# A mask bias for cross-attention scores: one row in bfloat16 where 128 rows in float32r were summed

**Profiler page.** How to read it: one execution, slowest core, us unless ns; L and a number is a source line. 1 busy time by engine, 2 the same in 40 slices (tenths; PEclk the granted TensorE clock), 3 DMA queues, 4 the chain that set the end, 5 groups by cost and what they waited for, 6 DMA issues and landing times. The chain is left out here.

```text
span 966.6 us, 15553 instructions
## 1 busy us (share of the span) xinstructions
PE 853.4 (88%) x5190; PEld 732.1 (76%) x5191; DVE 559.8 (58%) x1586; ACT 436.7 (45%) x1103; POOL 260.6 (27%) x450
## 2 busy tenths in 40 slices
PE   5999999999999999997889999896615999999990
PEld 4788889889898889996668778685314888888870
DVE  5677666665666666665676767675793323323325
ACT  3676565665565656663543343431621232232220
POOL 1323323323233232331020202112212344344330
PEclk9999999999999999999999999999756999999995
DMA  8001000000000000002354444242960111111118
GB/s 304 1 1 70 34 2 1 1 1 2 1 1 2 23 1 1 1 1 68 94 123 87 87 88 85 55 90 61 383 200 22 55 49 49 54 52 46 54 39 266
DMA packets 45069, 61.70 MB, mean 64 GB/s; under 512 B 2960, under 2 KB 35856, under 8 KB 44880
## 3 DMA queue, kind: packets, MB, share of 16 engines
q1 hardware_dynamic: 39152, 48.58, 18.0%
q0 software_dynamic: 3744, 10.23, 3.4%
q10 hardware_dynamic: 2112, 2.10, 0.7%
HBM read 34.81 MB, written 9.31 MB: 46 GB/s over the span
## 5 line engine op out<-in xcount | busy, mean ns | idle before, releaser
L302 POOL TENSOR_TENSOR prob<-prob,rinv 128x128 f32<-128x128 f32 (+1 forms) x256 | 124.2, 506 | 306.2 <-DVE rinv L394 304.0
L365 DVE TENSOR_TENSOR pT_lo<-bank_t,pT_hi 128x384 fp32r<-128x384 f32 x128 | 70.5, 550 | 98.0 <-ACT pT_hi L317 98.0
L317 ACT ACTIVATE pT_hi<-bank_t 128x384 fp32r<-128x384 f32 x128 | 62.8, 490 | 114.3 <-PE bank_t L507 114.3
L328 ACT ACTIVATE prob<-masked,negmax 128x128 f32<-128x128 f32 (+1 forms) x256 | 114.0, 454 | 0.0
L1510 DVE TENSOR_TENSOR f_xT_lo<-bank_o,f_xT_hi 128x256 fp32r<-128x256 f32 x39 | 16.6, 425 | 128.0 <-ACT f_xT_hi L1357 78.7
L427 DVE CUSTOM_DVE_ANT_0 masked<-bank_s,causal 128x128 f32<-128x128 f32 (+1 forms) x256 | 80.2, 350 | 9.2 <-PE bank_s L40 9.2
L38 PE MATMUL bank_s<-kT_hi,qT_hi 128*128 128x128 f32 (+1 forms) x256 | 80.9, 316 | 0.0
L783 POOL TENSOR_TENSOR b_prob<-b_prob,b_rinv 128x1024 f32<-128x1024 f32 x16 | 30.5, 1903 | 170.9 <-DVE b_rinv L880 170.9
L38 PE MATMUL bank_y<-WprojT_hi,oT_hi 128*128 128x256 f32 x256 | 72.0, 281 | 3.2 <-DVE oT_lo L365 3.2
L1655 PE MATMUL bank_y<-f_Wo,f_interT 128*128 x312 | 73.9, 380 | 0.8 <-ACT f_interT L1352 0.8
L40 PE MATMUL bank_y<-WprojT_hi,oT_lo 128*128 128x256 f32 x256 | 71.6, 280 | 0.0
(11 more groups left out here) (338 smaller groups left out, 2406.5 us busy)
## 6 DMA issues: line engine op xcount, KB each, us to landing
b_VW_hi<-b_VWs_hi SPq DMA_DIRECT2D x16, 512.0 KB, 6.7
b_VW_lo<-b_VWs_lo SPq DMA_DIRECT2D x16, 512.0 KB, 9.3
f_W_lo<-in_L_ffn_w_kernel_dram SPq DMA_DIRECT2D x16, 512.0 KB, 9.7
f_Wo<-in_L_ffn_wo_kernel_dram SPq DMA_DIRECT2D x8, 512.0 KB, 9.3
stage<-n_L_attn_weight_qkv_dram SPq DMA_DIRECT2D x5, 512.0 KB, 7.7
WqT<-in_L_xattn_Wq_dram SPq DMA_DIRECT2D x1, 2048.0 KB, 7.5
b_wo<-in_L_xattn_Wo_dram SPq DMA_DIRECT2D x1, 2048.0 KB, 9.4
xn_rows<-f_xn SPq DMA_DIRECT2D x4, 512.0 KB, 9.2
```

Of the source, the lines that this page charges most:

```text
L302: pool.tensor_tensor(prob[:, u % 3, a:b], prob[:, u % 3, a:b], rinv[:, u % 4, i:i + 1].to_broadcast([P, b - a]), ALU.mult)\
L317: act.activation(dst.hi, src, ACT.Copy).then_inc(half[n], 1)
L328: act.activation(prob[:, u % 3, a:b], masked[:, u % 2, a:b], ACT.Exp, scale=-1.0, bias=negmax[:, u % 4, i:i + 1], accum_out=rowsum[:, u % ...
L365: dve.tensor_tensor(dst.lo, src, dst.hi.bitcast(F32), ALU.subtract).then_inc(free[n], 1)
```

**Starting point.**

| | before |
|---|---|
| median of 3 runs | 968.56 us (968.35 to 969.27) |
| the profiled execution | 968.35 us, span 966.6 us |
| TensorE matmul (PE) busy over the span | 853.4 us (88%) |
| VectorE (DVE) | 559.8 us (58%) |
| ScalarE (ACT) | 436.7 us (45%) |
| GpSimd (POOL) | 260.6 us (27%) |
| cross-attention in the trace | about 453 to 665 us |
| matmuls of the mask bias (L995) | 32, of 394 to 398 ns each as recorded |

**Reference program.**

```python
q = (text_hidden @ Wq).reshape(B, T_text, N_HEADS, HEAD_DIM).transpose(0, 2, 1, 3)
k = (vision_tokens @ Wk)...; v = (vision_tokens @ Wv)...      # repeated over the groups
scores = jnp.einsum('bhtd,bhsd->bhts', q, k) / scale
scores = jnp.where(vision_mask[:, None, None, :], scores, -jnp.inf)
attn = jnp.nan_to_num(jax.nn.softmax(scores, axis=-1), nan=0.0)
out = jnp.einsum('bhts,bhsd->bhtd', attn, v)
return out.transpose(0, 2, 1, 3).reshape(B, T_text, N_HEADS * HEAD_DIM) @ Wo

x = x + _L0_attn_ref(_layernorm(x, axis=-1), ...)
x = x + _L0_xattn_ref(_layernorm(x, axis=-1), ctx_1024, mask_BxS2_bf1, ...)
x = x + _L0_ffn_ref(_layernorm(x, axis=-1), ...)
```

**Modification.** The bias is built on one partition in bfloat16 (`bias_bf`, 1 x 512) from a one-partition copy of the mask, and the matmul that adds it contracts over one row, with a stationary row of 128 ones in bfloat16, in place of 128 rows of 1/128 in float32r. The bias has the same shape in the free dimension (8 heads x 64 positions by a broadcast). ScalarE's conversion of the 1/128 matrix is gone. On VectorE a 1 x 512 conversion of the mask is added ahead of the masking of the context, and the bias is made right behind it and not after the statistics of the layer norm. TensorE now waits for the bias and the ones ahead of its first fill, not ahead of its first scores.

```diff
+        mask_bf = sb("mask_bf", [1, PAIRS * KP], BF16)
+        bias_bf = sb("bias_bf", [1, PAIRS * KP], BF16)
+        ones_bf = sb("ones_bf", [1, P], BF16)
         keep = sb("keep", [P, PAIRS * KP])
-        bias = sb("bias", [P, PAIRS * KP], F32R)
-        share = sb("share", [P, P])
-        share_r = sb("share_r", [P, P], F32R)
...
-                pool.memset(share[:], 1.0 / P).then_inc(consts, 1)
+                pool.memset(ones_bf[:], 1.0).then_inc(consts, 1)
...
-                act.wait_ge(consts, 2)
-                act.activation(share_r[:], share[:], ACT.Copy).then_inc(share_ready, 1)
...
                 dve.tensor_copy(keep[:], keep_u8[:]).then_inc(mask_ready, 1)
-                dve.wait_ge(mask_ready, 1)
+                dve.tensor_copy(mask_bf[:], keep_u8[0:1, :]).then_inc(mask_ready, 1)
+                dve.wait_ge(mask_ready, 2)
                 dve.tensor_tensor(ctxT[:], ctxT[:], keep[:], ALU.mult).then_inc(ctx_masked, 1)
+                dve.tensor_scalar(bias_bf[:], mask_bf[:], -1.0, -NEG, ALU.add, ALU.mult).then_inc(mask_ready, 1)
                 layer_norm_stats(0)
                 mean_and_variance(0)
-                dve.tensor_scalar(bias[:], keep[:], -1.0, -NEG, ALU.add, ALU.mult).then_inc(mask_ready, 1)
...
                 def scores(p, t):
-                    if (p, t) == (0, 0):
-                        pe.wait_ge(mask_ready, 2)
-                        pe.wait_ge(share_ready, 1)
...
-                        masked = bias[:, at:at + S2].unsqueeze(1).to_broadcast([P, NH // 2, S2])
-                        pe.matmul(bank[n][:].rearrange("p (h s) -> p h s", s=S2), share_r[:], masked,
+                        bias = bias_bf[:, at:at + S2].unsqueeze(1).to_broadcast([1, NH // 2, S2])
+                        pe.matmul(bank[n][:].rearrange("p (h s) -> p h s", s=S2), ones_bf[:, :], bias,
                                   start=False, stop=True, skip_group_check=True).then_inc(full[n], 1)
...
+                pe.wait_ge(mask_ready, 3)
+                pe.wait_ge(consts, 2)
                 pe.wait_ge(ctx_masked, 1)
                 for name in start:
                     fill(name)
```

More of the change, by code:

```diff
@@ L669, in cross_attention @@
         consts = sem("consts")
-        mask_ready, share_ready = sem("mask_ready"), sem("share_ready")
+        mask_ready = sem("mask_ready")
         ctx_masked = sem("ctx_masked")
```

**After the run.** The edit cost 0.65% of the run time.

The changed kernel takes 975.09 us (median; 972.92 to 977.61) beside 968.64 us before (968.17 to 969.27). The ratio is 1.0065, with a 95% interval of 1.0046 to 1.0084: slower by 4.5 to 8.1 us.

A forecast was written before the change was run, and what follows sets the result against it. The prediction took TensorE to set the pace for most of the time. To 968.6 us it added 2 us for broken overlap and 0.5 us for the start, about 971.1 us, with a range of 968.2 to 976.0 us.

The forecast's parts named there:

- TensorE sets the pace for most of the stage: In cross-attention, TensorE is busy 73.84 of 84.00 us and 96.57 of 105.00 us, with VectorE next.
- One row streams no faster than 128: At the 32 bias matmuls, one row streams the same 512 columns, so they gain next to nothing.
- The broken overlap: Around the 32 one-row bias matmuls, the weight load before, behind or both may no longer hide; entered as 2 us.
- The start: Ahead of TensorE's first fill, the added VectorE conversion and the bias take some 0.9 us, of which 0.5 us survives.
- The other side: At the bias matmuls, overlap unbroken and VectorE's scores sooner, hiding the start: 968 us, no change; chance 0.40 within 0.2%.

**Why the prediction was right in direction and too small in size.**

- **The main cause.** The change makes the kernel 6.4 us slower (975.09 beside 968.64 us) because each of the 32 bias matmuls contracts over one row amid matmuls of 128, and TensorE's weight loads stop hiding under the stream at the step in and the step out. The three start-to-start distances around a bias matmul, from the matmul ahead of it to the second one behind it, grow by 0.28 us (from 0.69 or 0.70 to 0.97 or 0.98 us at the first of each tile's two). With the row count alone reduced to one, in float32r, the kernel took 980.48 us; with the type alone changed to bfloat16 on 128 rows, 969.34 us, a ratio of 1.0001; with 96 rows in bfloat16 968.67 us and with 64 rows 974.87 us (one execution each). The page "TensorEngine Tiling (Array Packing)" of the Trainium skill, section Key Properties, states: "Changing tiling mode (not just tile) drains the TensorE"; its section Available Configurations has forms of 128, 64 and 32 rows. The traces fit this, as 96 rows run beside 128 at no cost and 64 and 1 rows do not, but no run shows which form a matmul took. That the row count does it is shown. How the 0.28 us divide between exposed loads and a drained array is not: they equal the two loads (0.09 and 0.19 us), but they appear as 0.10, 0.08 and 0.10 us.
- **TensorE sets the pace for most of the stage: right.** Of some 9.0 us added to its work 6.8 us arrived at the end of cross-attention; TensorE's own waits shrank by 2.0 us.
- **One row streams no faster than 128: right.** Two one-row matmuls side by side start 0.22 us apart, those of 128 rows 0.23 us.
- **The broken overlap, entered as 2 us: the step that failed.** The prediction named the mechanism and priced exposed loads at 6.1 us for one at each site and 12.2 us for both, and then took a third of the single exposure, on no row. The overlap breaks at every site and on both sides: 0.10 us up to the bias matmul, 0.08 us from it to the next, and 0.10 us from that to the one behind, 9.0 us over 32. It is below 12.2 us because the load of ones in bfloat16 takes 0.09 us and not 0.19; with one row in float32r, where that load takes 0.18 us, the sum is 12.5 us. Of the 9.0 us 6.8 us reached the end of the part, 4.8 us more than was entered. The prediction also left open whether rows or type would do it. Only the rows do.
- **The start, entered as 0.5 us: wrong, it is worth nothing.** TensorE's first fill moved by 0.56 us, with the added conversion at 0.40 us and the bias at 0.27 us, but the values' fill had waited 0.29 us for its weights, the fill behind it was on time, and the first scores began at 475.37 us with and without the change. With the old order of the start put back, and one bfloat16 row kept, the ratio to the kernel before was 1.0065, the same as with the change.
- **The other side, no change at 968 us: it did not come.** It needed an unbroken overlap. VectorE's waits for the bias matmuls rose, from 19.4 to 25.7 us.

The total of 971.1 us was thus 4.0 us short, with the measured time inside the stated range of 968.2 to 976.0 us.

**What to carry to other kernels.**

A matmul that contracts over few rows is no cheaper in a row of full ones: it streams its columns at the same pace, since two one-row matmuls side by side start 0.22 us apart and two of 128 rows 0.23 us. Going to 64 rows or to 1 and back cost 0.28 us here each time with bfloat16 weights, where 96 or 128 rows cost nothing. So when a small operand (a bias, a mask) is added in PSUM between full matmuls on a busy TensorE, spread it over the rows (repeated, with 1/128 as weights), or put the small ones side by side so that they share one step in and out: with the two one-row matmuls of each tile adjacent the step cost 0.26 us for both, and at the same mean granted clock of 0.961 the kernel took 972.16 and 972.37 us in place of 974.73 and 974.98 us. Look for it in the distance from start to start, summed over the three around the small matmul. The weight load is the weaker sign: with 128 rows in bfloat16 the bias's load also stood beside its own matmul, and nothing was lost. The recorded length of the matmul (0.39 us, against 0.40 before) hides it.

**What the runs showed of the hardware that was not expected.**

- A bias matmul of 96 rows behaves as one of 128, and one of 64 as one of 1: 0.70 us against 0.98 us over the same three distances.
- A weight load of 128 columns takes 0.09 to 0.10 us in bfloat16 and 0.18 to 0.19 us in float32r, whether it has 1 row or 128. With 128 rows that difference is worth nothing (ratio 1.0001); exposed, it adds about 0.10 us to the three distances (1.08 against 0.98 us). The kernels with one row in float32r and in bfloat16, both with the start as before, took 980.48 and 975.87 us, but part of that is clock: at the same mean granted clock of 0.959 they took 978.71 us and 976.76 to 977.46 us. The Trainium skill, page "TensorE: Matmul & The Clock Gate", section Weight-path perf modes, has the faster load for types other than FP32 with 128 columns. The traces agree for bfloat16.
- The time goes with the granted clock. The 23 recorded executions of the changed kernel fall into three groups by their mean clock: 972.51 to 973.13 us at 0.964, 974.72 to 975.60 us at 0.961, and 977.13 to 978.00 us at 0.959. The kernel before, in 17 executions, took 967.59 to 969.53 us at 0.961 and 969.90 to 970.66 us at 0.959. At 0.961 the medians are 974.98 and 968.56 us, so the loss of 6.4 us stands at equal clock; the wider scatter of the changed kernel goes with that of its clock.
- The short dips of the clock shift from trace to trace. In the profile after the change it is 0.83 from 480 to 490 us, and matmuls of 512 columns stand 0.43 us apart there and not 0.23 us, at the lower of the clock's two levels, 1.2 GHz. Ahead of that dip TensorE had been idle for 2.46 us; before the change it was idle for 2.66 us at the same place and the clock stayed at 1.00. What decides where a dip falls stays open.
